# Two-layer network on one core: the first layer's mix pipeline reordered, the back projection given four slots, the squares moved to ScalarE

## The edit

On DVE the recurrence of the next chunk is opened at the end of an iteration, ahead of the gate, where it stood at the head of the following one; the norms, the residual and the closing steps change places, and two of them are cut in two. On ACT the ReLUs of the first half come ahead of the exponentials, and ACT squares each half of kf itself. On PE the back projection writes all four row tiles into pA and signals once, and the gate reads them in one instruction. PE waits for the mixed weights at its first projection and no longer at the start of the stage. Cut to its core:

```diff
                 def project(k, n):
                     s = chunk(k)[1]
                     if n == 0:
                         pe.wait_ge(hT_ready, k + 1)
+                        if k == 0:
+                            pe.wait_ge(mixed, 1)
...
-                def back(k, j):
-                    if j == 0:
-                        pe.wait_ge(sg_ready, k + 1)
-                        pe.wait_ge(kf_ready, 2 * k + 2)
-                    if j >= 2:
-                        pe.wait_ge(o_read, CT * k + j - 1)
-                    for q in range(KH):
-                        mm = pe.matmul(pO[:, j % 2, 0:D], kf[:, q, j * P:(j + 1) * P], Wfv[:, q], start=(q == 0), stop=(q == KH - 1))
+                def back(k):
+                    pe.wait_ge(sg_ready, k + 1)
+                    pe.wait_ge(kf_ready, 2 * k + 2)
+                    for j in range(CT):
+                        for q in range(KH):
+                            mm = pe.matmul(pA[:, j], kf[:, q, j * P:(j + 1) * P], Wfv[:, q], start=(q == 0), stop=(q == KH - 1))
                     mm.then_inc(back_done, 1)
 
                 kvw.wait(pe)
                 cmw.wait(pe)
-                pe.wait_ge(mixed, 1)
...
                     if live(t - 4):
-                        for j in range(CT):
-                            back(t - 4, j)
+                        back(t - 4)
...
                     for o in range(HALF * half, HALF * half + HALF):
                         act.wait_ge(fk_done, KH * k + o + 1)
                         act.activation(kf[:, o], pF[:, o % 2], ACT.Relu).then_inc(fk_free, 1)
-                    act.drain().then_inc(relu_ready, 1)
+                    act.drain()
+                    part = kf[:, HALF * half:HALF * half + HALF]
+                    act.activation(part, part, ACT.Square).then_inc(kf_ready, 1)
...
                 for t in range(NK + STAGES - 1):
+                    if live(t - 4):
+                        relus(t - 4, 0)
                     if live(t - 2):
                         weights(t - 2, 0)
-                    if live(t - 4):
-                        relus(t - 4, 0)
...
+
+                def norm_third(k):
+                    at = tile0(k)
                     nn.apply(dve, lambda j: w[:, j], lambda j: x0[:, at + j]).then_inc(n3_ready, 1)
...
                     cn.stats(dve, c, lambda j: x1[:, k % 2, j], a_read)
+
+                def residual_norm(k):
                     if k:
                         dve.wait_ge(turned_c, k)
...
-                def squares(k, half):
-                    dve.wait_ge(relu_ready, 2 * k + half + 1)
-                    part = kf[:, HALF * half:HALF * half + HALF]
-                    dve.tensor_tensor(part, part, part, ALU.mult).then_inc(kf_ready, 1)
-
                 def gated(k):
                     s, at = chunk(k)[1], tile0(k)
-                    for j in range(CT):
-                        dve.wait_ge(back_done, CT * k + j + 1)
-                        dve.tensor_tensor(sg[:, j], sg[:, j], pO[:, j % 2, 0:D], ALU.mult).then_inc(o_read, 1)
+                    dve.wait_ge(back_done, k + 1)
+                    dve.tensor_tensor(sg[:], sg[:], pA, ALU.mult).then_inc(o_read, 1)
...
                 for t in range(NK + STAGES - 1):
-                    if live(t - 2):
-                        wkv_open(t - 2, 0)
                     if live(t):
                         norm_first(t)
+                    if live(t - 2):
+                        wkv_sums(t - 2, 0)
+                    if live(t - 3):
+                        residual(t - 3)
+                    if live(t - 2):
+                        wkv_close(t - 2, 0)
+                    if live(t - 3):
+                        residual_norm(t - 3)
+                    if live(t - 2):
+                        wkv_open(t - 2, 1)
+                    if live(t):
+                        norm_second(t)
+                    if live(t):
+                        norm_third(t)
                     if t == 0:
...
                         dve.sem_inc(mixed, 1)
-                    if live(t - 4):
-                        squares(t - 4, 0)
-                    if live(t - 2):
-                        wkv_sums(t - 2, 0)
-                    if live(t - 3):
-                        residual(t - 3)
-                    if live(t - 2):
-                        wkv_close(t - 2, 0)
-                        wkv_open(t - 2, 1)
-                    if live(t - 4):
-                        squares(t - 4, 1)
-                    if live(t):
-                        norm_second(t)
                     if live(t - 2):
                         wkv_sums(t - 2, 1)
                     if live(t - 3):
                         mix_in(t - 3)
                     if live(t - 2):
                         wkv_close(t - 2, 1)
+                    if live(t - 1):
+                        wkv_open(t - 1, 0)
                     if live(t - 4):
                         gated(t - 4)
```

More of the change, by code:

```diff
@@ L409, in phase_mix @@
                                                         r.sem("cT_read"))
-        a_ready, xm_ready, fk_done, fk_free, relu_ready, kf_ready = (r.sem("a_ready"), r.sem("xm_ready"), r.sem("fk_done"),
-                                                                     r.sem("fk_free"), r.sem("relu_ready"), r.sem("kf_ready"))
+        a_ready, xm_ready, fk_done, fk_free, kf_ready = (r.sem("a_ready"), r.sem("xm_ready"), r.sem("fk_done"),
+                                                                     r.sem("fk_free"), r.sem("kf_ready"))
         r_done, sg_ready, back_done, o_read, x_done, res_in = (r.sem("r_done"), r.sem("sg_ready"), r.sem("back_done"),
@@ L483, in out_project @@
                     if k >= 2:
-                        pe.wait_ge(o_read, CT * (k - 1))
+                        pe.wait_ge(o_read, k - 1)
                     for j in range(CT):
@@ L503, in receptance @@
                     else:
-                        pe.wait_ge(o_read, CT * k)
+                        pe.wait_ge(o_read, k)
                     for j in range(CT):
```

## The program it belongs to

```python
x = _ln(x, ln0_w, ln0_b)
h = _ln(x, ln1_w, ln1_b)
xx = _time_shift(h)
xk = h * tmk + xx * (1 - tmk)          # the same for xv, xr
k, v = xk @ Wk.T, xv @ Wv.T
sr = sigmoid(xr @ Wr.T)
att = _wkv(-exp(time_decay), time_first, k, v)   # running maximum and two running sums
x = x + (sr * att) @ Wo.T
h2 = _ln(x, ln2_w, ln2_b)
xx2 = _time_shift(h2)
xk2 = h2 * cmk + xx2 * (1 - cmk)       # the same for xr2
kf = square(relu(xk2 @ Wfk.T))         # 256 -> 1024
kv = kf @ Wfv.T                        # 1024 -> 256
return x + sigmoid(xr2 @ Wfr.T) * kv
```

## Baseline

| | |
|---|---|
| median time | 3187.8 us |
| lowest to highest of 3 runs | 3186.88 to 3189.84 us |
| the profiled execution's own time | 3183.83 us |
| its span in the profile | 3182.0 us |
| mean granted TensorE clock | 0.895 |
| PE busy | 2514.7 us (79%) |
| DVE busy | 1937.8 us (61%) |
| ACT busy | 1338.8 us (42%) |

### One profiled run, no edit

The page is one execution under the profiler, slowest core; times in us unless marked ns, Lnnn a source line. Parts: engine busy times, 40 slices in busy tenths (PEclk is TensorE's granted clock), DMA queues, the critical chain, the costliest instruction groups (busy, mean ns, idle before and its releaser), DMA issues. The chain is left out here.

```text
span 3182.0 us, 49679 instructions
## 1 busy us (share of the span) xinstructions
PE 2514.7 (79%) x14847; PEld 1397.9 (44%) x14847; DVE 1937.8 (61%) x4213; ACT 1338.8 (42%) x2966; POOL 105.9 (3%) x263
## 2 busy tenths in 40 slices
PE   5678787694988748999999999984478887668786
PEld 2234444462656422434433344433345555445554
DVE  4787776633122538888788887827644569962323
ACT  2343433323231432666566666661245554412222
POOL 1100000000000000000000000001000000000000
PEclk7889998896999966999999999997689989878998
DMA  3000000001000132011111100000000000000000
GB/s 107 20 7 14 14 7 7 7 14 40 1 0 0 63 122 58 25 30 32 33 25 31 39 24 22 2 22 14 0 1 1 1 1 1 1 30 1 27 0 26
DMA packets 76474, 69.20 MB, mean 22 GB/s; under 512 B 18454, under 2 KB 74006, under 8 KB 76230
## 3 DMA queue, kind: packets, MB, share of 16 engines
q1 hardware_dynamic: 72966, 64.47, 6.8%
q10 hardware_dynamic: 3264, 1.77, 0.2%
HBM read 48.72 MB, written 16.78 MB: 21 GB/s over the span
## 5 line engine op out<-in xcount | busy, mean ns | idle before, releaser
L1387 DVE TENSOR_REDUCE att_mx<-att_MX 128x1 f32<-128x512 f32 (+3 forms) x1280 | 704.8, 604 | 142.1 <-DVEq L1385 113.6
L1374 ACT ACTIVATE att_Pr<-att_ST 128x512 f32<-128x512 f32 (+3 forms) x1280 | 581.3, 541 | 296.4 <-ACTq L1373 279.8
L1256 PE MATMUL att_MX<-att_K,att_Q 48*128 48x512 bf16 (+3 forms) x1280 | 345.2, 361 | 77.2 <-PEq L1255 67.4
L1280 PE MATMUL att_ST<-att_Q,att_K 51*128 51x512 bf16 (+7 forms) x2560 | 337.8, 347 | 9.6 <-PEq L1278 8.0
L1300 PE MATMUL att_OV<-att_Pr,att_Vg 128*32 128x512 f32 (+3 forms) x2560 | 302.6, 545 | 0.1
L1256 PEld LDWEIGHTS att_MX<-att_K,att_Q 48*128 48x128 bf16 x1280 | 99.4, 94 | 389.2 <-issue 369.5
L497 PE MATMUL mix_pF<-mix_xm,cmw_Wfk 128*128 128x512 f32 x256 | 133.2, 676 | 66.9 <-ACT mix_kf L563 59.7
L1280 PEld LDWEIGHTS att_ST<-att_Q,att_K 51*128 51x128 bf16 (+1 forms) x2560 | 140.2, 94 | 93.1 <-issue 45.6
L517 PE MATMUL mix_pO<-cmw_Wfv,mix_kf 128*128 128x256 f32 x512 | 125.7, 408 | 30.3 <-DVE mix_sg L742 23.4
L925 PE MATMUL ffn_pF<-ffn_fT,ffn_w1T 128*128 128x512 f32 x256 | 117.0, 613 | 17.4 <-PEq L923 17.4
L517 PEld LDWEIGHTS mix_pO<-cmw_Wfv,mix_kf 128*128 128x128 f32 x512 | 104.3, 206 | 50.4 <-DVE mix_sg L742 26.2
(11 more groups left out here) (328 smaller groups left out, 4080.4 us busy)
## 6 DMA issues: line engine op xcount, KB each, us to landing
qk_pieces<-qkv_piece SPq DMA_DIRECT2D x48, 256.0 KB, 2.6
att_Q<-qk_pieces SPq DMA_DIRECT2D x384, 32.0 KB, 1.8
att_K<-qk_pieces SPq DMA_DIRECT2D x336, 32.0 KB, 1.8
mix_xin<-in_x SPq DMA_DIRECT2D x8, 512.0 KB
mix_xres<-in_x SPq DMA_DIRECT2D x8, 512.0 KB, 3.7
out<-x SPq DMA_DIRECT2D x8, 512.0 KB, 2.9
mod_wmod<-in_L_wmod SPq DMA_DIRECT2D x2, 1536.0 KB, 8.2
ffw_w<-in_w SPq DMA_DIRECT2D x2, 1024.0 KB, 6.6
```

The source lines that it names most:

```text
L1256: mm = pe.matmul(MX[:, (u[0] + half) % 3, 0:cols], Q[k, 0, mxg[1], c, p, rr * P:(rr + 1) * P], K[k, 0, mxg[1], w, p, 0:cols], start=True, ...
L1280: mm = pe.matmul(ST[:, 2 * p + half, r0:], K[k, part, eg[1], n // CT, p, n % CT * P:(n % CT + 1) * P], Q[k, part, eg[1], c, p, r0:], start ...
L1374: act.activation(Pr[:, e % 2, 2 * half + p, r0:], ST[:, 2 * p + half, r0:], ACT.Exp).then_inc(p_ready, 1)
L1387: return dve.tensor_reduce(mx[:, c % 2, half, p, rr, w:w + 1], MX[:, (u[0] - 1) % 3, 0:cols], AX.X, ALU.max)
```

## Forecast, written ahead of the run

No engine saturated, a ring of waits in the mix stage; PE's smaller relief sets the end: 83 - 8 + 13 = 88 us, from 3187.8 to about 3100 us, range 3066 to 3134.

## On the chip

The kernel now needs 3.1% less time.

The changed kernel takes 3092.06 us in the median (3090.52 to 3092.77 us, 4 runs), the kernel before 3188.82 us beside it (3186.88 to 3192.99 us, 4 runs): a ratio of 0.9694, 95% interval 0.9677 to 0.9711. That is 96.8 us less; 88 us less were forecast, and the range held the time.

A forecast was written before the change was run, and what follows sets the result against it.

The forecast's parts named there:

- the engines wait for each other in a ring: First layer's mix stage: no engine saturated; PE loses 59.7 us to ReLUs and 23.4 us to back slots; all goes.
- ReLUs first: On ACT, ReLUs ahead of the exponentials, so PE no longer waits for ReLUs queued behind them, 59.7 us over the stage.
- The forecast iteration of about 62 us: Full iteration of the first layer's mix stage, before 77.5 and 76.3 us, would be about 62 us.
- the smaller of the two engines' reliefs: Mix stage: DVE is relieved of 134.8 us, PE of 83.1 us; the smaller was said to set the end.
- 83 us of PE's waits: Mix stage: PE's 59.7 us of waiting for ReLUs and 23.4 us at the two-slot back projection all go.
- some 8 us of new ones: Mix stage: new waits cost some 8 us, as gating starts after the whole projection and the exponentials come later.
- A return of some 13 us from the fill, the split norms and the clock: Opening without waiting for mixed weights, splitting normalisations and a higher granted clock from denser PE work return about 13 us.
- Squares nearly free on ACT: ACT takes 16 squares, about 31 us estimated; little expected on the path, because DVE normalises meanwhile.
- The strongest way to a slower time: ReLUs and squares delay exponentials, gate waits for four slots; eight iterations lose 10.4 us gain plus 1: 3196 us; slower 0.03.

## Review

### Why the prediction was right, and where its sum was not

The change gained 96.8 us (3188.8 to 3092.1 us), 88 us were forecast. The main cause is that the engines hardly wait for each other any more in the pipeline's full iterations, the rounds of the loop in which all five steps have work (iterations 5 to 7): the fifth went from 77.5 to 59.9 us, the sixth from 76.3 to 59.9 us. In the sixth DVE lost its waits at the gate for the back projection (8.2 us), for ReLUs (2.1 us) and for the second norm's root, which POOL makes (1.6 us), and its two squares (4.6 us), 16.5 us together; all that it still waits for another engine is 1.5 us, and its list of work now sets the time. The stage as a whole ended 100.4 us earlier, at 618.3 instead of 718.8 us: the three full iterations gave 51.9 us of it, iterations 8 and 9, in which no new chunk is normed, 33.4 us, and the stretch up to the end of iteration 4 15.6 us. The code behind the stage was the same and took some 9 us longer in that profile, which is about what it varied by between the profiles of all kernels.

- **That the engines wait for each other in a ring, which the change opens: right.** PE's wait for ReLUs fell from 59.7 to 9.8 us and its wait for back slots, the places in PSUM that DVE has to read before PE can write them again, from 23.4 us to nothing. Each of four parts alone, put into the kernel before, shortened the stage: ReLUs first 29.6 us, the recurrence opened early 19.2 us, four slots 31.4 us, squares on ACT 21.2 us. The forecast iteration of about 62 us, with PE and DVE both nearly full, is near the 59.9 us measured, in which PE is busy for 57.6 us and DVE for 52.9 us.
- **That the smaller of the two engines' reliefs (PE's 83.1 us against DVE's 134.8 us) sets the end: wrong for the full iterations.** (DVE's sum took its waits at the gate only up to 700 us; over the whole stage PE's stays the smaller all the more.) In the full iterations it is DVE's list that sets the time. With the squares alone put back on DVE the iteration grew from 59.9 to 64.6 us, by just two squares, and with the squares alone moved to ACT the kernel before gained 21 us although PE's waits hardly changed. PE's list is nearly as long: with 2.5 us of DVE's gate left out the iteration still took 59.4 us, and with some 3 us of PE's projection left out it took 59.9 us. In iteration 8, where no norms fill DVE's list, PE's list counts: with that part of the projection left out it fell from 58.7 to 53.7 us. Because both lists end up nearly equal, the sum over PE gave a fair number all the same; that is in part luck.
- **83 us of PE's waits, less some 8 us of new ones: about right as a sum.** From 30 us to the end of the stage, PE's waits for ReLUs and for back slots fell from 83.1 to 9.8 us together, by 73.3 us where 75 us were forecast. But the largest new wait stood elsewhere: DVE's for the exponentials, now behind the ReLUs and squares, rose from 4.9 to 24.2 us, in iterations 8 and 9. Some of what that cost was avoidable: with the exponentials first in iterations 8 to 11 the ninth took 42.7 instead of 51.9 us, the eighth 2.2 us more, and the stage ended 7.8 us earlier.
- **A return of some 13 us from the fill, the split norms and the clock: too small, and this is the term that was mis-sized.** Over the same stretch PE was busy 22.4 us less, with nearly the same instructions at a higher clock, and its other idle time fell by 4.8 us (78.1 us in all, less the 73.3 us above): 27 us where 13 us were forecast. Of the fill, PE's first hidden product started 4.4 us earlier (190.8 instead of 195.2 us).
- **Squares nearly free on ACT: right.** One takes 1.91 us there, 2.29 us on DVE. Left out altogether, they return 4.8 us at the stage's end and nothing in the full iterations. The Trainium skill (ScalarE: Activation LUTs, Rules for kernel authors) says to use VectorE and not ScalarE for a multiplication, with a figure for bf16 and operations of a single source; for this fp32 square, which on DVE is a product of two operands, ACT was the faster one.
- **ReLUs first: the part that I named first, and not needed.** Undone alone, it cost nothing (3087.6 us). Once the recurrence is opened ahead of the gate, the exponentials are over soon enough even ahead of the ReLUs: PE waits for these 0.6 us in a full iteration. On the kernel before, ReLUs first and the early opening each save about 20 us in iterations 8 and 9, and the whole change 33 us; they seem to relieve the same wait there, but these two were not run together without the rest.
- **Four slots and the early opening need each other.** With two slots put back the changed kernel's stage grew by 58.3 us, though four slots alone gained only 31.4 us: the gate behind the opening starts later, so PE waits about 8 us in each full iteration for the second slot, twice the 4.0 us of before. With the opening alone put back behind the gate DVE stands 5.7 us at the gate, and the kernel takes 3116.0 us.

The strongest way to a slower time, that the ring would close elsewhere, showed only in iterations 8 and 9. Two things stay open: how much of the gain the clock gives by itself, since no run holds it fixed, and what the new places on DVE's list and the later wait for the mixed weights give, since neither was run alone. To the new places on DVE's list belongs at least the end of DVE's wait for the second norm's root, which stayed with each of the four other parts alone (12.8 to 13.2 us over the stage).

### What to carry to other kernels

In a pipeline of engines with fixed lists, look at one full iteration for an engine that waits for hardly anything: if there is one, what shortens its list shortens the iteration, until the next engine is full. An engine's busy time and waits always add up to the iteration, so that sum proves nothing; take work off one engine at a time and see whether the iteration moves. When an engine must wait at a step, move work that is already possible ahead of it, but give the other side buffers enough to run through, since the later reading holds it up. Look at the iterations that fill and empty the pipeline apart from the full ones: the best order there was another one, and was worth 7.8 us at the stage's end here.

### What the runs showed of the hardware

Behind its long waits PE was slower as well, by TensorE's clock. In the kernel before, eight instructions of the hidden product took 3.60 us in one go, and the next eight, behind 10.03 us of idle time, 5.17 us:

```profile
347.12 3.60 PE L497 MATMUL mix_pF<-mix_xm,cmw_Wfk 128*128 128x512 f32 x8
360.75 5.17 PE L497 MATMUL mix_pF<-mix_xm,cmw_Wfk 128*128 128x512 f32 x8 [10.03 <-ACT mix_kf L563]
```

The granted clock was 1.00 from 345.0 to 350.7 us, 0.71 from 360.7 to 366.0 us, behind the wait, and 1.00 again from 366.0 to 372.0 us. The Trainium skill (TensorE: Matmul & The Clock Gate, What's actually happening) says that the clock is halved when the engine has been idle and full when it has been busy; the trace agrees. Over the whole iteration the granted clock was 0.91, part of it at the level of 1.2 GHz, and 1.00 (2.4 GHz throughout) in the changed kernel, whose longest wait of PE in a full iteration is 1.6 us. PE's busy time for as many instructions fell from 60.8 to 57.6 us.

Over the stage the time was saved in just the two products that had stood behind the waits, the hidden one and the back projection (busy us, mean ns, idle time before; first the kernel before, from 30 to 720 us, then the changed one, from 30 to 640 us):

```profile
L497 PE MATMUL mix_pF<-mix_xm,cmw_Wfk 128*128 128x512 f32 x256 | 133.2, 676 | 66.9 <-ACT mix_kf L563 59.7 <-DVE mix_xm L729 7.2
L517 PE MATMUL mix_pO<-cmw_Wfv,mix_kf 128*128 128x256 f32 x512 | 125.7, 408 | 30.3 <-DVE mix_sg L742 23.4 <-DVE mix_kf L736 5.5 <-ACT mix_sg L570 1.4
```

```profile
L499 PE MATMUL mix_pF<-mix_xm,cmw_Wfk 128*128 128x512 f32 x256 | 121.5, 627 | 19.9 <-DVE mix_xm L734 10.1 <-ACT mix_kf L561 9.8
L517 PE MATMUL mix_pO<-cmw_Wfv,mix_kf 128*128 128x256 f32 x512 | 112.1, 380 | 2.5 <-ACT mix_sg L570 2.5
```

They fell by 11.7 and 13.6 us, and the stage's other products hardly changed. The forecast had the clock as one part of some 13 us; PE's busy time alone fell by 23 us over iterations 5 to 11. How much of that shortened the kernel is not known, since in the full iterations DVE sets the time.
